# Weights of the first pass loaded by quarters of columns and turned by VectorE, modulation and bias rows by broadcast products

## What was changed

Wk, Wq, Wv and Wo are each loaded by four transfers, one for each quarter of the columns, so that a stream transpose of VectorE in blocks of 32x32 turns a quarter of the matrix; the catalogue and W2 likewise. TensorE's turns of these are left out, and ScalarE's and GpSimd's copies ahead of them. Only fWv is still turned by TensorE. The modulation rows sa and ca come from TensorE products whose stationary operand is a broadcast column of silu(c), summed over the four blocks, and VectorE turns the result into columns; the bias rows of k and q come from products of the broadcast column sa with the turned weights. The channels of the normalised tile's high and low parts are stored in the order of the quarters. The jobs of PREP and the loads stand at other steps, now up to step 51 in place of 37.

```diff
-PREP = {0: ["", "", "bk", "bq"], 1: ["sc", ""], 3: ["v0", ""], 5: ["v1", ""], 6: ["v2", ""], 7: ["v3", ""],
-        8: ["bv", ""], 9: ["", "ga"], 10: ["", "o0"], 11: ["", "o1"], 12: ["", "o2"], 13: ["", "o3"], 14: ["sb", ""],
-        16: ["cat0", ""], 17: ["cat1", ""], 18: ["", "gb"], 19: ["cat2", ""], 20: ["cat3", ""], 21: ["", "fv0"],
-        22: ["u0", ""], 23: ["", "fv1"], 24: ["u1", ""], 25: ["", "fv2"], 26: ["u2", ""], 27: ["", "fv3"],
-        28: ["u3", ""], 30: ["bc", ""], 32: ["", "bfv"], 34: ["", "w20"], 36: ["", "w21"]}
-PREP_STEPS = 38
-MOD2_LOADS = {-1: 0, 1: 1, 6: 2, 10: 3}
+PREP = {0: ["bq", ""], 6: ["", "ga"], 13: ["sb", ""], 17: ["", "cat0"], 18: ["gb", "cat1"], 19: ["", "cat2"],
+        20: ["", "cat3"], 22: ["", "fv0"], 23: ["u0", ""], 25: ["", "fv1"], 26: ["u1", ""], 28: ["", "fv2"], 29: ["u2", ""],
+        31: ["", "fv3"], 32: ["u3", ""], 34: ["bc", ""], 35: ["", "bfv"], 37: ["", "w20"], 39: ["", "w21"],
+        41: ["", "v0"], 42: ["", "v1"], 43: ["", "v2"], 44: ["", "v3"], 45: ["", "bv"], 47: ["", "o0"], 48: ["", "o1"],
+        49: ["", "o2"], 50: ["", "o3"]}
+PREP_STEPS = 52
+MOD2_LOADS = {-1: 0, 1: 1, 6: 2, 9: 3}
...
+        sa4_col = mod_turn[:, 0, :].rearrange("p (j t) -> p j t", t=DH)[:, :, 0]
...
+        def slab(raw, b):
+
+            return raw.rearrange("p (g j f) -> p g j f", j=KB, f=DH)[:, :, b, :]
...
+            def quarter_load(raw, src, i, signal):
+                sp.dma_start(raw[quarter(i), :].rearrange("p (g f) -> p g f", f=P),
+                             src[:, i * P:(i + 1) * P].rearrange("(g t) f -> t g f", t=DH)).then_inc(signal, 16)
+
+            def turned_load(raw, src, signal):
+                for i in range(KB):
+                    quarter_load(raw, src, i, signal)
+
+            def row_load(row, src, signal):
+                sp.dma_start(row, src.rearrange("(a n) -> a n", a=1).to_broadcast([P, row.shape[1]])).then_inc(signal, 16)
+
+            turned_load(raw_k, Wk, wk_in)
             for b in range(KB):
                 sp.dma_start(wm_in[:, :, b, :], wm[:, b, 0:2, :]).then_inc(wma_in[b], 16)
-            sp.dma_start(raw_k[:], Wk.rearrange("(r p) f -> p r f", p=P)).then_inc(wk_in, 16)
             sp.dma_start(xin[:, 1, :], xt[rows(1), :]).then_inc(x_in[1], 16)
-            sp.dma_start(raw_q[:], Wq.rearrange("(r p) f -> p r f", p=P)).then_inc(wq_in, 16)
-
-            def row_load(row, src, signal):
-                sp.dma_start(row, src.rearrange("(a n) -> a n", a=1).to_broadcast([P, row.shape[1]])).then_inc(signal, 16)
-
             row_load(bk_row[:], bk, bias_in)
+            turned_load(raw_q, Wq, wq_in)
             row_load(bq_row[:], bq, bias_in)
...
-                if i == 0:
-                    sp.dma_start(raw_v[:], Wv.rearrange("(r p) f -> p r f", p=P)).then_inc(v_in, 16)
-                if i == 1:
...
-                    for b in range(KB):
-                        sp.dma_start(bv_row[:, b * P:(b + 1) * P].rearrange("p (i d) -> p i d", d=DH),
-                                     bv.rearrange("(a i j d) -> a j i d", a=1, i=KB, j=KB)[:, b].to_broadcast([P, KB, DH])).then_inc(rows_in, 16)
-                if i == 2:
-                    for r in range(KB):
-                        for b in range(KB):
-                            sp.dma_start(raw_o[:, r, b * P:(b + 1) * P].rearrange("p (i d) -> p i d", d=DH),
-                                         strided(Wo[r * P:(r + 1) * P, :], b)).then_inc(o_in, 16)
-                if i == 4:
-                    sp.dma_start(raw_cat[:, 0:2, :], W1.rearrange("(r e) i d -> (e i) r d", r=2)).then_inc(cat_in, 16)
-                    sp.dma_start(raw_cat[0:PV, 2, :], Wp.rearrange("e q d -> (e q) d")).then_inc(cat_in, 16)
-                    sp.dma_start(raw_cat[PV:PV + E, 2, :], Wg).then_inc(cat_in, 16)
-                if i == 6:
-                    sp.dma_start(raw_fv[:], fWv.rearrange("(r p) f -> p r f", p=P)).then_inc(fv_in, 16)
-                if i == 7:
-                    for b in range(KB):
-                        sp.dma_start(raw_w2[:, b, :, :], W2[:, b * P:(b + 1) * P, :].rearrange("e p i -> p e i")).then_inc(w2_in, 16)
-                if i == 8:
+                if i in (4, 5, 7, 8):
+                    n = (4, 5, 7, 8).index(i)
+                    cols = slice(n * P, (n + 1) * P)
+                    sp.dma_start(raw_cat[quarter(n), 0:E, :], W1[:, :, cols].rearrange("e i f -> i e f")).then_inc(cat_in, 16)
+                    sp.dma_start(raw_cat[quarter(n), E:E + PV // DH, :],
+                                 Wp[:, :, cols].rearrange("(g e) q f -> (e q) g f", g=PV // DH)).then_inc(cat_in, 16)
...
+                if 20 <= i < 24:
+                    quarter_load(raw_v[:].rearrange("p b n -> p (b n)"), Wv, i - 20, v_in)
+                if 24 <= i < 28:
+                    quarter_load(raw_o, Wo, i - 24, o_in)
...
-                if i == -1:
-                    pool.wait_ge(wq_in, 16)
-                    for b in range(KB):
-                        nc.gpsimd.tensor_copy(in_quads(q_turn[b]), quads(raw_q, b)).then_inc(pq_done, 1)
-                    pool.wait_ge(mod1_done, KB)
-                    nc.gpsimd.tensor_copy(wtmp[:], mod1[:]).then_inc(mod1n_done, 1)
...
-            act.wait_ge(wk_in, 16)
-            for b in range(KB):
-                nc.scalar.copy(in_quads(k_turn[b]), quads(raw_k, b)).then_inc(pk_done, 1)
-            act.wait_ge(mod1_done, KB)
-            for v in (1, 0):
-                nc.scalar.copy(mod1p[:, v, :].rearrange("p (j i d) -> p i j d", i=KB, j=KB),
-                               mod1[:, v, :].rearrange("p (i j d) -> p i j d", i=KB, j=KB)).then_inc(mod1p_done, 1)
+            def xn_high(i, s):
+                act.wait_ge(xn_done, i + 1)
+                wait_count(act, m_done, i - 1)
+                wait_count(act, xnl_done, i - 1)
+                nc.scalar.copy(quarters(xn_hi[:, s, :]), natural(xn[:, s, :])).then_inc(xnh_done, 1)
+
+            xT_high(-1, 1)
+            xn_high(0, 0)
             act.wait_ge(prep_taken, TAKE["sa"] + 1)
             for b in range(KB):
-                hi_scaled(f"k{b}", wk_hi[:, b, :], ca4_col[:, b:b + 1])
+                act.wait_ge(k_turned, b + 1)
+                nc.scalar.activation(wk_hi[:, b, :], k_turn[b], ACT.Copy, scale=ca4_col[:, b:b + 1]).then_inc(prep_hi, 1)
             for b in range(KB):
-                hi_scaled(f"q{b}", wq_hi[:, b, :], ca4_col[:, b:b + 1])
-
+                act.wait_ge(q_turned, b + 1)
+                nc.scalar.activation(wq_hi[:, b, :], q_turn[b], ACT.Copy, scale=ca4_col[:, b:b + 1]).then_inc(prep_hi, 1)
...
-            normed(0, 0)
-
-            for b in range(KB):
-                dve.wait_ge(wma_in[b], 16)
-                if b == 0:
-                    ins = nc.vector.tensor_scalar(mod1[:], wm_in[:, :, b, :], c_col[:, 2, b:b + 1], None, ALU.mult)
-                else:
-                    dve.wait_ge(mod1_done, b)
-                    ins = nc.vector.scalar_tensor_tensor(out=mod1[:], in0=wm_in[:, :, b, :], scalar=c_col[:, 2, b:b + 1],
-                                                         in1=mod1[:], op0=ALU.mult, op1=ALU.add)
-                ins.then_inc(mod1_done, 1)
...
+            dve.wait_ge(wk_in, 16 * KB)
+            for b in range(KB):
+                nc.vector.transpose(groups(k_turn[b]), slab(raw_k[:], b)).then_inc(k_turned, 1)
+            xT_low(0, 0)
             statistics(1, 1)
             mean_var(1, 1)
             var_eps(1, 1)
...
+            full("sa")
+            for n in (1, 0):
+                for i in range(KB):
+                    nc.vector.transpose(mod_turn[quarter(i), n, :],
+                                        ps[quarter(i), n, i * P:(i + 1) * P]).then_inc(bias_turned, 1)
+            dve.wait_ge(bias_turned, 2 * KB)
+            taken_by(nc.vector.tensor_scalar(ca4_col[:], groups(mod_turn[:, 1, :])[:, :, 0], 1.0, None, ALU.add), "sa")
+            for b in range(KB):
+                low(f"k{b}", k_turn[b], ca4_col[:, b:b + 1], wk_hi[:, b, :], wk_lo[:, b, :]).then_inc(wlo_done, 1)
             normed(1, 1)
...
+            dve.wait_ge(wq_in, 16 * KB)
+            for b in range(KB):
+                nc.vector.transpose(groups(q_turn[b]), slab(raw_q[:], b)).then_inc(q_turned, 1)
...
-                    if j in ("v0", "v1", "v2", "v3"):
-                        dve.wait_ge(prep_taken, TAKE[j] + 1)
-                        accumulate(acc_v[:], wvT[:, b, :], sa_col[:, b:b + 1], b == 0)
+                    if j[0] == "v":
+                        dve.wait_ge(v_in, 16 * KB)
+                        nc.vector.transpose(quarters(wvT[:, b, :]),
+                                            slab(raw_v[:].rearrange("p b n -> p (b n)"), b).rearrange(
+                                                "p (i j) f -> p i j f", j=KB)).then_inc(w_turned, 1)
+                        dve.wait_ge(w_turned, W_TURNS[j] + 1)
+                        accumulate(acc_v[:], wvT[:, b, :], sa4_col[:, b:b + 1], b == 0)
```

(150 more changed lines are left out.)

179 lines of the change are left out of this document (69 added, 110 removed).

## What the kernel has to compute

```python
def reference(...):
    mod = (_silu(c) @ wmod).reshape(1, 6, 1, 512)
    sa, ca, ga, sb, cb, gb = (mod[:, v] for v in range(6))
    ga = (2 * (ga >= 0) - 1) * maximum(abs(ga), 0.25)      # gb the same
    h = _layernorm(x) * (1 + ca) + sa
    q, k = elu(h @ Wq.T + bq) + 1, elu(h @ Wk.T + bk) + 1   # 16 heads of 32
    v = h @ Wv.T + bv
    KV = einsum('bhsd,bhsm->bhmd', k, v)
    Z = 1.0 / (einsum('bhsd,bhd->bhs', q, k.sum(axis=2)) + 1e-06)
    x = x + ga * (einsum('bhsd,bhmd,bhs->bshm', q, KV, Z).reshape(x.shape) @ Wo.T + bo)
    h = _layernorm(x) * (1 + cb) + sb
    V = h @ fWv.T + fbv
    r = V @ Wg.T + bg                                       # 8 experts
    n = sqrt(sum((V @ Wp[e].T) ** 2)) / sqrt(8)             # for each expert e
    s = _ln(r, g_r, b_r) + sigmoid(alpha) * _ln(n, g_c, b_c)
    w, sel = softmax of the 2 largest of s
    delta = sum over the selected e of w_e * (silu(V @ W1[e].T + b1[e]) @ W2[e].T + b2[e])
    return x + gb * (V + delta)
```

## Baseline

| | before |
|---|---|
| median of 3 runs | 1301.69 us (1300.53 to 1303.69) |
| the profiled execution | 1299.58 us |
| its span in the profile | 1297.6 us |
| PE busy | 1237.9 us (95%) |
| DVE busy | 1017.8 us (78%) |
| ACT busy | 545.6 us (42%) |
| POOL busy | 560.9 us (43%) |
| mean granted clock of TensorE | 0.981 |

### One profiled run, no edit

How to read it: one execution, slowest core, us unless ns; L and a number is a source line. 1 busy time by engine, 2 the same in 40 slices (tenths; PEclk the granted TensorE clock), 3 DMA queues, 4 the chain that set the end, 5 groups by cost and what they waited for, 6 DMA issues and landing times.

```text
span 1297.6 us, 18770 instructions
## 1 busy us (share of the span) xinstructions
PE 1237.9 (95%) x5846; PEld 1017.8 (78%) x5846; DVE 1017.8 (78%) x2259; ACT 545.6 (42%) x1131; POOL 560.9 (43%) x404
## 2 busy tenths in 40 slices
PE   6979999999999999999589999999999999999998
PEld 6768777778778888887478887888888888888787
DVE  6778989988888778776667877777778777787764
ACT  3344444545455445544233434334344343343431
POOL 2333333433344444443444545546455464454531
PEclk7989989999999999999899999999999999999999
DMA  6566433434344443331413223132231321312201
GB/s 211 172 157 183 143 116 103 127 101 123 104 131 130 130 128 125 119 125 66 105 42 98 69 78 98 50 98 75 73 98 57 90 83 64 99 62 85 82 18 49
DMA packets 138130, 131.92 MB, mean 102 GB/s; under 512 B 26680, under 2 KB 91320, under 8 KB 138032
## 3 DMA queue, kind: packets, MB, share of 16 engines
q1 hardware_dynamic: 138032, 130.73, 32.7%
HBM read 80.88 MB, written 49.81 MB: 101 GB/s over the span
## 4 chain that ended last, share of the span: by engine, by line
PE 63%; POOL 12%; DVE 11%; issue 7%; ACT 4%; DMA 2%; SPq 2%; POOLq 0%; DVEq 0%; ACTq 0%
PE ps L1470 20%; PE ps L1471 19%; PE ps L1475 19%; POOL xb L659 6%; POOL rrs L698 3%; PE ps L1673 2%; POOL rstd L691 2%; DVE x L1298 2%; DVE xT_lo L1305 1%; SPq L530 1%; DVE marked L1388 1%; DMA xn_scratch<-xn 1%; PE ps L1567 1%; PE ps L1483 1%; ACT xn L867 1%
## 5 line engine op out<-in xcount | busy, mean ns | idle before, releaser
L685 POOL TENSOR_TENSOR cn<-c,half 128x16 f32<-128x16 f32 x32 | 104.1, 3254 | 281.9 <-DVE c L1333 281.9
L647 POOL TENSOR_TENSOR ks_acc<-ks_acc,zk 128x512 f32<-128x512 f32 x64 | 83.0, 1297 | 233.4 <-DVE zk L1207 233.4
L1470 PE MATMUL ps<-wk_hi,xT_hi 128*128 128x512 f32 x256 | 103.9, 406 | 9.9 <-ACT xT_hi L761 8.0
L1470 PE MATMUL ps<-g_hi,qT_hi 128*128 128x512 f32 x256 | 104.6, 409 | 7.7 <-ACT qT_hi L831 7.7
L783 ACT ACTIVATE exp_q<-zq 128x512 f32<-128x512 f32 x64 | 40.5, 632 | 169.5 <-DVE zq L1181 169.5
L651 POOL TENSOR_TENSOR xn_lo<-xn,xn_hi 128x512 fp32r<-128x512 f32 x64 | 108.7, 1699 | 6.5 <-ACT xn_hi L803 6.5
L1470 PE MATMUL ps<-k_hi,xn_hi 128*128 128x512 f32 x256 | 104.2, 407 | 0.0
L1470 PE MATMUL ps<-wq_hi,xT_hi 128*128 128x512 f32 x256 | 103.5, 404 | 0.0
L1471 PE MATMUL ps<-wk_lo,xT_hi 128*128 128x512 f32 x256 | 103.2, 403 | 0.0
L1470 PE MATMUL ps<-v_hi,xT_hi 128*128 128x512 f32 x256 | 102.9, 402 | 0.0
L1471 PE MATMUL ps<-k_lo,xn_hi 128*128 128x512 f32 x256 | 102.1, 399 | 0.0
(11 more groups left out here) (257 smaller groups left out, 3354.8 us busy)
## 6 DMA issues: line engine op xcount, KB each, us to landing
xin<-_attn_hidden_states_dram SPq DMA_DIRECT2D x64, 256.0 KB, 3.0
q_scratch<-qf SPq DMA_DIRECT2D x64, 256.0 KB, 3.2
xin<-_attn_hidden_states_dram SPq DMA_DIRECT2D x32, 512.0 KB, 4.1
q_in<-q_scratch SPq DMA_DIRECT2D x128, 128.0 KB, 2.8
out_dram<-qf SPq DMA_DIRECT2D x64, 256.0 KB, 2.0
xn_scratch<-xn SPq DMA_DIRECT2D x62, 256.0 KB, 2.0
xq<-xn_scratch SPq DMA_DIRECT2D x248, 64.0 KB, 2.5
wm_in<-in_L_wmod_dram SPq DMA_DIRECT2D x4, 1024.0 KB, 5.6
```

Source lines behind the costliest of these rows:

```text
L647: nc.gpsimd.tensor_tensor(ks_acc[:], ks_acc[:], kf[:, s, :], ALU.add).then_inc(ks_done, 1)
L685: nc.gpsimd.tensor_tensor(cn[:].rearrange("p h e -> p (h e)"), c2[:].rearrange("p h e -> p (h e)"), half[:], ALU.pow).then_inc(cn_done, 1)
L1470: nc.tensor.matmul(dst, ah, bh, start=start and n == 0, stop=False)
```

## Measured

The edit saved 1.6% of the run time.

The changed kernel takes 1278.98 us (median of 4 runs, 1278.65 to 1280.46) against 1301.11 us (median of 4 runs) for the kernel before on the same chip. The ratio is 0.9835, with a 95% interval of 0.9808 to 0.9862: 22.1 us less.

A forecast was written before the change was run, and what follows sets the result against it. The prediction took TensorE to set the pace in the first pass. TensorE work 9, smaller loads 4 and the start 5, less 2 for VectorE, made 16 us off 1301.7, so 1286 us, range 1274 to 1299.

The forecast's parts named there:

- TensorE sets the pace, so 9 us less of its work are 9 us less time: First pass: TensorE limits; dropped turns (about 8 us) and column sums (3), less 2.5 for bq's row, save about 9 us.
- Smaller loads give 4 us back: Stretches like 80 to 100 us, TensorE idle 4.0 us at clock 0.83: smaller load portions recover some 4 us.
- The start gives 5 us: Start, first key product waiting until 29.7 us: the new order gains 5 us by the time tiles run steadily.
- The loads that the prediction feared to land 8 us late: Start, strongest way to the other side: 512 byte pieces land some 8 us late; with VectorE overruns, about 1308 us.
- VectorE pays 2 us, having 1.7 us to spare in a step: Steps 41 to 50: a turn and further operation each, 1.5 to 2.5 us against 1.7 spare; 2 us subtracted.
- VectorE's relief in the early steps: Earlier steps: relieved because their modulation no longer meets the turns' follow-up work; no size given.

## Afterwards

### Why the prediction's time was within its range and its largest term wrong

The measured gain of 22.1 us lies above the 16 us forecast, and the time of 1279.0 us inside the range of 1274 to 1299. The way in which the terms were to make it did not come true, so part of that is luck. The profiles of the two kernels lie 20.7 us apart, and the terms are read from them; "keys of tile n" is the moment at which VectorE takes that tile's keys out of PSUM.

**Main cause.** No single part makes the 22 us. The largest is the queue of SyncE: before, sixteen transfers of Wo in 128 byte pieces were issued in a row, held the queue for 10.76 us, and made one tile 6.4 us late. Spreading only these transfers over four steps of the old kernel took that hole away and 8.9 us in all (1291.0 against 1299.9 us). The start gave 6.1 us. Between tiles 5 and 16 another 7.1 us came: about 3.1 go with two stretches in which TensorE had been granted a clock down to 0.51, and about 4 with the sums and scalings of Wv and Wo, which left steps that VectorE sets (four steps fell from some 9.67 to 8.93 us; an operation added to such a step costs 0.7 us). Of the 20.7 us, 0.7 were lost again up to tile 63, and 1.8 came behind it and are within what the same second pass varies by.

**"TensorE sets the pace, so 9 us less of its work are 9 us less time": this step failed.** It was read from a plain stretch, 400 to 500 us, and carried over to all steps. In steps 2 to 16 VectorE also sums the modulation rows, at 1.78 us each, and sets them at 8.94 us. Four extra TensorE turns in twelve of these steps cost nothing (tile 16 at 178.47 against 178.61 us), while one extra VectorE operation in eight of them cost 0.7 us each. The turns taken from TensorE here were worth nothing; what was worth 0.7 us each was VectorE's scaling of Wo that hung on them, and Wv's sums at most 0.3 us each. In a plain late step four turns are worth 0.43 us. But in the steps behind tile 16 as a whole, where cat, W2, Wv and Wo are now turned by VectorE, the changed kernel is 0.7 us slower, with the turns of TensorE gone.

**"Smaller loads give 4 us back": right in direction, undersized.** The prediction saw TensorE idle and at a lower clock from 80 to 100 us and expected some 4 us back from smaller portions, without saying what the engines waited for. It was one wait of VectorE, 6.76 us, behind the issuing queue, and all of it went: 6.4 us. The size of the portions was not the point. Wo's transfers are larger now, four of 256 KB in place of sixteen of 64 KB, and the old ones did no harm when only four stood in a row.

**"The start gives 5 us": 6.1 us measured.** All stretches are counted from the column 1 + ca, which scales Wk and Wq and which the first key product waits for. One move alone, the second tile's turn behind the first key product, gives 2.6 us, and earlier sums of the key's bias row another 1.0. The changed kernel is 9.2 us shorter from that column to tile 3's keys, and has the column 3.1 us later. The 5.6 us between were not taken apart; the products at 0.40 us in place of 0.63 lie in them. The loads that the prediction feared to land 8 us late did not set this: VectorE turned Wk from 10.31 us on, and in the kernel before even the copy of Wk ahead of its turns began only at 12.76 us.

**"VectorE pays 2 us, having 1.7 us to spare in a step": 0.9 us in the steps meant, and the room was wrong.** The first key product of tiles 45, 46 and 47, among steps that carry a turn and a further operation, in the changed kernel:

```profile
432.94 0.39 PE L1475 MATMUL ps<-wk_hi,xT_hi 128*128 128x512 f32 x1
...
442.21 0.40 PE L1475 MATMUL ps<-wk_hi,xT_hi 128*128 128x512 f32 x1
...
450.58 0.39 PE L1475 MATMUL ps<-wk_hi,xT_hi 128*128 128x512 f32 x1
```

TensorE kept its 8.37 us a tile from tile 39 to tile 63 but for this one pitch of 9.27 us: VectorE fell behind in the loaded steps and caught up between them. The 1.7 us were step length less busy time; 0.6 of it are waits for ScalarE that VectorE cannot use. Its room is 1.13 us, and an operation put last in the step costs 1.78 us, since it meets GpSimd's. Extra operations in eight such steps lengthened a step by 0.7 us.

The errors ran against each other. 9 us were expected from TensorE's work, of which nothing net is seen. Against that, the hole gave 2.4 us more than forecast and the start 1.1; VectorE's relief in the early steps, named but given no number, gave 4; its cost came out 1.3 us under the forecast (0.7 us lost behind tile 16, all in all); and 3.1 us that go with the clock and 1.8 behind tile 63 were not foreseen. That these nearly cancel is luck.

### What to carry to other kernels

Who sets a step is read from the steps' own lengths and from who waits in them, stage by stage: a busy share taken from plain steps says nothing about steps with extra work. An engine's room is the step less its own round including the waits it cannot fill; here 1.1 us, not the 1.7 us of idle time. What the room allows also depends on where an operation stands: the same one took 0.68 us in one place and 1.78 in another. Transfers that a step depends on should not stand in an in-order queue behind many small ones: look at the queue's slices before blaming bandwidth.

### What the runs showed of the hardware

The time for which a transfer holds SyncE's queue was not one figure. A 64 KB transfer in 128 byte pieces took 0.65 to 0.67 us (10.76 us for sixteen, 2.58 for four), and most of 256 KB in rows of 2 KB 0.34 to 0.46 us, some up to 1.8. A quarter load, 256 KB in pieces of 512 bytes, took 0.43 us in the middle of the pass, but 1.69 us at the start, in a stretch in which the DMA engines' busy share reads 1.07 (7.9 to 14.7 us). In the changed kernel:

```profile
7.91 6.74 SPq L505 DMA_DIRECT2D raw_q<-in_L_attn_Wq_dram  x4
...
255.69 0.43 SPq L505 DMA_DIRECT2D raw_o<-in_L_attn_Wo_dram  x1
```

The Trainium skill, "DMA: Bandwidth & Descriptors", section "Issuing engines are not separate DMA queues", says that the time to initiate a transfer is usually small beside the transfer. For one of Wo's the trace agrees, with 0.67 us of the queue against 2.8 us from issue to landing; but sixteen in a row add up to 10.76 us, and that is what the next tile waited for.

A VectorE operation on two SBUF operands of 512 float32 took 0.68 us alone and 1.78 us when it started 0.5 us behind GpSimd's 1.74 us operation.

TensorE's granted clock fell to 0.50 behind short bursts of one-column products in some executions and not in others with the same bursts: in the kernel before from 119 to 122 us behind 24 of them and from 177 to 184 us behind 16, with Wo's transfers spread only behind the 16 and half as long, and behind neither with the second tile's turn later and the bias sums earlier. What decides it stays open.

The start of the kernel before varied too: 1 + ca came at 18.81 us in its own profile and at 19.80 to 21.22 us in those of its four variants, about as much as the larger of the two moves tried there was worth (2.6 us). Some 1.6 us of it is the clock of the sixteen one-column products ahead of the column: 1.84 us at a granted clock of 1.00, 3.41 to 3.46 us at 0.50. So only stretches counted from that column could be compared, and the start's 6.1 us are measured against the earliest column of the five. The changed kernel and its two variants had the keys of tile 3 at 59.40 to 59.60 us.
